# Moving the residual, the bias and the PSUM evacuation of an output convolution from VectorE to ScalarE

**Profiler page.** One profiled execution on the slowest core, in us unless ns is written; L12 is line 12 of the kernel. 1 busy time (PEld: TensorE's weight loads), 2 busy tenths in 40 slices (PEclk: granted clock), 3 DMA queues, 4 the chain that ended last, 5 costly groups with the idle time before them and its releaser, 6 DMA issues.

```text
span 5384.5 us, 93779 instructions
## 1 busy us (share of the span) xinstructions
PE 4700.4 (87%) x27996; PEld 2164.6 (40%) x27996; DVE 5108.9 (95%) x4012; ACT 3445.7 (64%) x4253; POOL 246.4 (5%) x111
## 2 busy tenths in 40 slices
PE   4888898889888898888888888888888888888887
PEld 2344343434444444344443344343444444443433
DVE  8999999999999999999999999999999999999998
ACT  6666656666566665666656666566655766566664
POOL 1000020000100002000010001100010000100001
PEclk9999999999999999999999999999999999999999
DMA  7889878888698977889778887788877898788886
GB/s 234 202 207 213 189 177 213 210 208 204 172 215 208 218 188 176 201 212 215 193 180 205 212 210 192 183 211 213 209 188 190 209 217 212 176 199 207 211 212 169
DMA packets 678175, 1084.88 MB, mean 201 GB/s; under 512 B 118208, under 2 KB 562592, under 8 KB 677792
## 3 DMA queue, kind: packets, MB, share of 16 engines
q1 hardware_dynamic: 636320, 929.92, 73.2%
q10 hardware_dynamic: 41472, 151.01, 9.8%
HBM read 625.91 MB, written 150.99 MB: 144 GB/s over the span
## 4 chain that ended last, share of the span: by engine, by line
PE 41%; issue 21%; DVE 14%; SPq 11%; DMA 7%; ACT 3%; POOL 1%; DVEq 1%; POOLq 0%; ACTq 0%
PE p_off L529 26%; PE p_out L529 15%; DMA samp_dn<-samp 7%; DVE near L701 4%; DVE near L712 3%; SPq L243 3%; DVE samp L689 2%; DVE near L726 2%; ACT near L405 1%; ACT pick L477 1%; SPq L292 1%; SPq L290 1%; SPq L304 1%; SPq L291 1%; SPq L285 1%
## 5 line engine op out<-in xcount | busy, mean ns | idle before, releaser
L529 PE MATMUL p_off<-ring,wt 128*64 128x384 f32 x18432 | 3060.7, 487 | 28.9 <-issue 21.9
L529 PE MATMUL p_out<-samp_up,wt 128*64 128x384 f32 x4608 | 1693.5, 520 | 587.6 <-DMA samp_dn<-samp 390.6
L529 PEld LDWEIGHTS p_off<-ring,wt 128*64 128x64 f32 x18432 | 1423.2, 137 | 1590.2 <-issue 1381.0
L529 PE MATMUL p_out<-samp_dn,wt 128*64 128x384 f32 x4608 | 1697.7, 521 | 0.0
L477 ACT ACTIVATE pick<-p_off,bias 128x764 f32<-128x764 f32 (+1 forms) x768 | 688.8, 897 | 1060.7 <-PE p_off L529 1060.6
L405 ACT ACTIVATE near<-ring 128x2313 f32<-128x2313 f32 x385 | 822.2, 2136 | 744.5 <-DVE samp L689 743.4
L529 PEld LDWEIGHTS p_out<-samp_up,wt 128*64 128x64 f32 x4608 | 640.5, 145 | 1544.0 <-issue 1378.3
L701 DVE COPY_PREDICATED near<-pick,ring 128x2313 f32<-128x2313 uint32 x384 | 1058.2, 2756 | 165.5 <-ACT pick L477 163.7
L479 ACT ACTIVATE shift<-p_off,bias 128x768 f32<-128x768 f32 x768 | 686.7, 894 | 0.0
L735 DVE TENSOR_TENSOR near<-ring,near 128x1544 f32<-128x1544 f32 x384 | 677.9, 1765 | 0.1
L721 DVE TENSOR_TENSOR near<-near,ring 128x1544 f32<-128x1544 f32 x384 | 676.6, 1762 | 0.1
(11 more groups left out here) (48 smaller groups left out, 590.2 us busy)
## 6 DMA issues: line engine op xcount, KB each, us to landing
ring<-in_x SPq DMA_DIRECT2D x3079, 144.0 KB, 3.8
out<-res SPq DMA_DIRECT2D x1536, 96.0 KB, 3.2
stat_in<-in_x ACTq DMA_DIRECT2D x288, 512.0 KB, 4.7
samp_up<-samp SPq DMA_DIRECT2D x384, 289.5 KB, 3.9
samp_dn<-samp SPq DMA_DIRECT2D x384, 289.5 KB, 4.7
samp_up<-samp SPq DMA_DIRECT2D x760, 48.2 KB, 4.6
samp_dn<-samp SPq DMA_DIRECT2D x760, 48.2 KB, 4.7
ring<-in_x SPq DMA_DIRECT2D x36, 512.0 KB, 4.8
```

What stands on the lines that cost most here:

```text
L529: mm = nc.tensor.matmul(dst[half * HALF:(half + 1) * HALF, g, 0:W], wt[:, conv_no, dx, :], src[:, g, dx:dx + W], start=(dx == 0), stop=(dx ...
```

**Starting point.**

| what | before |
|---|---|
| median of 3 runs | 5438.11 us (5430.02 to 5448.48) |
| profiled execution, its own time | 5386.36 us |
| its span | 5384.5 us |
| busy: VectorE (DVE), TensorE (PE), ScalarE (ACT) | 5108.9 us (95%), 4700.4 us (87%), 3445.7 us (64%) |
| L658, the evacuation on VectorE, x384 | 389.2 us, mean 1014 ns |
| L479, ScalarE reading one offset tile from PSUM, 128x768, x768 | mean 894 ns |
| VectorE's L658 waiting for the output convolution | 30.6 us in 21 waits |
| VectorE's L710 waiting for the y pick | 38.7 us in 153 waits |
| ScalarE's pick waiting for TensorE | 1060.6 us in 597 waits |
| ScalarE's lay_left waiting for L689 | 743.4 us in 383 waits |
| output convolution waiting for samp_dn | 390.6 us in 205 waits |

**Reference program.**

```python
v   = group_norm(x, 16 groups)
off = (sigmoid(conv3x3(v, w_off) + b_off) - 0.5) * 2      # 64 planes: x and y offset of each channel
samp = bilinear sample of v, every pixel moved by its offset (under one pixel, reflected at the edges)
out = x + conv3x3(samp, w_dcn) + b_dcn
```

**Change tried.** ScalarE writes residual plus bias into the PSUM tile p_out (seed). The output convolution accumulates onto it. ScalarE copies the sum to res (evacuate). VectorE's L658 is gone, and the output's bias is made on ScalarE. Evacuation of n-4 and seed of n-3 stand in ScalarE's step n, after lay_left of n and ahead of the x pick of n. For each image after the first, the small matmuls that make the output bias (output_mean) move from behind the offset convolutions of step 3 to the end of step 2. Ahead of the first step there is one extra output convolution.

```diff
 # SyncE
-                hold(sp, "sp", out_done, n + AHEAD - NX + 1 + CREDIT)
+                hold(sp, "sp", seeded, n + AHEAD - NX + 1 + CREDIT)
 # ScalarE
+            def evacuate(b, i, u):
+                n = b * STEPS + i * U + u
+                act.wait_ge(out_mm, n + 1 + CREDIT)
+                act.wait_ge(stored[u % NO], (uses(b, i, u - 2, NO) + 1) * STORED)
+                nc.scalar.activation(res[:, u % NO], p_out[:, :, 0:W], ACT.Copy).then_inc(out_done, 1)
+
+            def seed(b, i, u):
+                act.wait_ge(out_done, b * STEPS + i * U + u + CREDIT)
+                nc.scalar.activation(p_out[:, :, 0:W], ring[:, u % NX, MID, :, 1:W + 1], ACT.Identity,
+                                     bias=bias[:, 2:3]).then_inc(seeded, 1)
+
+            def output_bias(images):
+                act.wait_ge(out_bias_mm, images)
+                nc.scalar.activation(bias[:, 2:3], p_stat[:, 4 + OUTC:5 + OUTC], ACT.Identity,
+                                     bias=raw_bias[:, 2:3], scale=-1.0).then_inc(out_bias_set, 1)
...
             def step(b, i, u, s, fresh):
...
+                if not (fresh and s <= LAG):
+                    evacuate(b, i, u - LAG - 1)
                 if s == LAG and not fresh:
-                    act.wait_ge(out_mm, n - LAG + CREDIT)
                     scale_output(b + 1)
+                    act.wait_ge(seeded, n - LAG + CREDIT)
+                    output_bias(b + 1)
+                if s == LAG:
+                    act.wait_ge(out_bias_set, b + 1)
+                if not (fresh and s < LAG):
+                    seed(b, i, u - LAG)
 
                 act.wait_ge(samp_done, n - 1 + CREDIT)
                 for k in range(2):
 # TensorE
                             mm = nc.tensor.matmul(dst[half * HALF:(half + 1) * HALF, g, 0:W], wt[:, conv_no, dx, :],
-                                                  src[:, g, dx:dx + W], start=(dx == 0), stop=(dx == KW - 1))
+                                                  src[:, g, dx:dx + W], start=(dx == 0 and not onto),
+                                                  stop=(dx == KW - 1), skip_group_check=onto)
...
-                pe.wait_ge(out_done, n + CREDIT)
-                conv(p_out, OUTC, samp_up[:, a], samp_dn[:, a]).then_inc(out_mm, 1)
+                pe.wait_ge(seeded, n + 1 + CREDIT)
+                conv(p_out, OUTC, samp_up[:, a], samp_dn[:, a], onto=True).then_inc(out_mm, 1)
...
+            pe.wait_ge(tiles_ready, 3)
+            conv(p_out, OUTC, samp_up[:, 0], samp_dn[:, 0]).then_inc(out_live, 1)
...
                 offsets(b, i, u, s)
...
-                if s == LAG and not fresh:
-                    output_mean(b + 1)
                 if not (fresh and s < LAG):
                     output(b, i, u - LAG)
+                if s == LAG - 1 and not fresh:
+                    output_mean(b + 1)
 # VectorE
-                nc.vector.scalar_tensor_tensor(res[:, u % NO], p_out[:, :, 0:W], bias[:, 2:3],
-                                               ring[:, u % NX, MID, :, 1:W + 1],
-                                               ALU.add, ALU.add).then_inc(out_done, 1)
```

More of the change, by code:

```diff
@@ L173, in conv_kernel @@
         out_done = sem("out_done")
+        out_live = sem("out_live")
+        seeded = sem("seeded")
         held = {"sp": sem("sp_held"), "dve": sem("dve_held")}
@@ L448, in _ @@
             act.sem_inc(tanh_done[1], CREDIT)
+            act.sem_inc(out_done, CREDIT)
+            act.sem_inc(seeded, CREDIT)
             scale_offsets(1)
@@ L452, in _ @@
             offset_bias(1)
+            output_bias(1)
+            act.wait_ge(out_live, 1)
             lay_left(0, 0, 0, 0)
@@ L498, in _ @@
             images(act, step)
+            for late in range(U - LAG, U):
+                evacuate(B - 1, ITERS - 1, late - 1)
+                seed(B - 1, ITERS - 1, late)
+            evacuate(B - 1, ITERS - 1, U - 1)
         @block.tensor
@@ L521, in _, with conv @@
             pe.wait_ge(weights_ready, 1)
-            def conv(dst, conv_no, above, below):
+            def conv(dst, conv_no, above, below, onto=False):
                 for g in range(G):
@@ L638, in variance @@
                 nc.vector.tensor_copy(mean[:, 0:1], p_stat[:, 2:3]).then_inc(mean_ready, 1)
[L640 to L643, removed]
             partition_stats(1)
@@ L647, in _ @@
             variance(1, False)
-            output_bias(1)
             dve.sem_inc(samp_done, CREDIT)
[L651 to L657, removed]
-                nc.vector.scalar_tensor_tensor(res[:, u % NO], p_out[:, :, 0:W], bias[:, 2:3],
-                                               ring[:, u % NX, MID, :, 1:W + 1],
-                                               ALU.add, ALU.add).then_inc(out_done, 1)
             dve.wait_ge(tiles_ready, 3)
@@ L727, in sample @@
                                         ALU.mult).then_inc(v_xprod, 1)
[L728 to L733, removed]
                 dve.wait_ge(v_xprod, n + 1)
@@ L752, in _ @@
             y_lerp(last, B - 1, ITERS - 1, U - 1)
-            for late in range(U - LAG, U):
-                result(B - 1, ITERS - 1, late)
 def kernel(x, L0_conv_w_off, L0_conv_b_off, L0_conv_w_dcn, L0_conv_b_dcn):
```

**Effect.** The kernel now needs 2.0% more time.

| what | before | after |
|---|---|---|
| median | 5434.07 us (5384.70 to 5448.48, 4 runs) | 5531.01 us (5522.44 to 5546.64, 4 runs) |
| span of the profiled execution | 5384.5 us | 5534.7 us |
| VectorE busy | 5108.9 us (95%) | 4804.4 us (87%) |
| ScalarE busy | 3445.7 us (64%) | 4044.4 us (73%) |

The ratio is 1.0198, with a 95% interval of 1.0129 to 1.0267. Measured once more, beside seven runs of the kernel before (median 5413.66 us), the changed kernel took 5537.08 us, a ratio of 1.0223 (1.0150 to 1.0296). It is slower by about 2%.

The account below looks back on a forecast made before the run. VectorE was taken to bound the kernel, with the new ScalarE work lengthening its step: 269 us added, less waits of about 75, 69 and 55, plus 35 at image starts, about +105, so 5543 us, range 5450 to 5620.

Parts of the forecast that it names:

- The loss of each step: From L689 to L701, copy out and seed make the chain 5.85 us and the step 13.7 us, adding 269 us.
- Waits swallowed by it: Earlier waits absorbed by the longer step: about 75 us for the x pick, 69 at L710 and L658, 55 guessed.
- The image starts: At seven image starts TensorE's offset convolutions wait for output_mean, which waits for ScalarE's new weights: 5 us each, 35 us.
- The sum: All terms of the forecast together: about +105 us, so 5543 us.
- The strongest way to the other side: Most steps already held by samp_dn and TensorE, so VectorE's shorter step shows: about 5400 us; faster by over 0.3%: 0.12.

**Why the prediction was right.**

The main cause of the measured 2% is where the new work stands. Each step of VectorE is opened by a select (L701 before, L724 after) that needs the x pick, and ScalarE comes to the pick only after the end of VectorE's samp operation (L689, then L712) and its own copy of the left neighbour (lay_left). The copy out and the seed were put between lay_left and the pick. That made the way from samp to the select 5.72 us instead of 5.15, although VectorE had one operation less to do in it, and the undisturbed step 13.60 us instead of 13.01. With all of the work kept and only moved behind the x pick and its tanh, the kernel took 5411.1 us against 5392.9 for the kernel before, +0.3% instead of +2%. With it ahead of the pick again, except at the seven image starts, it took 5489.8 us, +2.0%. With two ScalarE operations of that size put at the same place in the kernel before, and nothing taken from VectorE, it took 5497.4 us, +1.8%.

Term by term:

- *The loss of each step.* Forecast: 5.85 us for the chain from samp to the select, 0.7 us more for the step, 269 us in all. Measured: 5.72 us, and 0.59 us between the undisturbed steps, which is 226 us over 383. The copy out took 0.79 us and not 0.9, and the seed followed it after 0.03 us and not 0.12; these two made the forecast too long.
- *Waits swallowed by it.* Forecast: 199 us, with 55 of them guessed. Measured in the traces: what the steps took beyond undisturbed ones fell from 287 to 205 us, and 54 of the 205 are new at the image starts, so 136 us were swallowed. This was over-sized.
- *The image starts.* Forecast: 5 us each, 35 in all. Measured: about 7.8 us each beyond the undisturbed 13.6, 54 in all. This term was mis-sized, and the clock is the part that was left out: TensorE had waited 8.95 us for the new weights, the granted clock was 0.52 (the 1.2 GHz level) in the window in which it went on, and the x pick came 6.85 us after the start of the offset matmuls (772.95 to 779.80), where 4.11 us is the figure of an undisturbed stretch at full clock (3037.86 to 3041.97 in the variant with everything late). That is 2.7 of the 7.8 us. The Trainium skill, TensorE: Matmul & The Clock Gate, section "Part 1: The HAM clock gate", has 1.2 GHz as the state of an idle array and 2.4 GHz as that of a busy one, and the trace agrees. With the new work ahead of the pick, and the bias matmuls ahead of the offset convolutions, at these starts alone, and everything late elsewhere, the kernel took 5451.8 us against 5411.1, 41 us more.
- *The start of the kernel.* The extra convolution ahead of the first step was not in the sum; the first samp came 3.7 us later (92.98 against 89.31).
- *The sum.* 226 - 136 + 54 + 4 = 148 us, against 150.2 us between the two spans. These terms are the difference of two traces taken apart, so that they add up is no proof of them. Between the medians it was 97 us at first, less because the profiled execution of the kernel before took 5386.4 us where its median was 5434.1, and 123 us when measured again, and the forecast was 105. The mechanism was right; that the number came so close to 97 is in part luck. The errors of the terms, -43, +63, +19 and +4 us, partly cancel, and the medians of the kernel before lay between 5392.9 and 5434.1 us from one series of runs to the next.

By place in the image (one trace each), the loss is uneven. In the middle steps, 9 to 43, the changed kernel took only 39 us more than the kernel before, 0.14 us a step; in the first nine it took 82 us more, with the 54 of the image starts in them, and in the last four 22. So in the middle most of the 0.59 us of a step goes into time that was waited away before.

The strongest way to the other side was that most steps were already held by the wait for samp_dn, the shifted copy of samp, and by TensorE, with ScalarE's two operations inside that wait. It is half right. 167 of 383 steps of the kernel before are undisturbed, and VectorE waited for the x pick in only 107, so the loss shows. But the loop behind those waits comes into force in more steps as soon as VectorE's own work gets shorter, and this is why the 389 us of L658 that VectorE was relieved of bring nothing even where ScalarE's work does not stand in the way. With the work moved behind the pick the undisturbed step was 12.22 us, yet VectorE's waits for the x pick rose from 163.7 to 456.9 us, and the mean of the middle steps was 13.86 us against 13.77 before. A loop over two steps sets them: samp, its shifted copies landing, output convolution, x offset convolution, x pick, interpolation. With that kernel's wait for the copies taken away (the output convolution reads samp itself, which leaves out the shift by a row), it took 4905.4 us, 9% under the kernel before, and 329 of 383 steps were within 0.1 us of 12.24. That the same loop sets the waits of the kernel before was not tested there; its own waits for the copies, 390.6 us in 205, and its 27.5 us for two middle steps speak for it.

The Trainium skill, Perfetto Trace Analysis, section "Identifying the Most-Contended Engine", advises to optimise the engine with the highest occupancy first. Here VectorE has the highest busy share, 95%, and no run shows a gain from relieving it while TensorE's wait for the copies stood: its busy time fell by 306 us in the best such variant, with a ratio of 1.0033. What counted was which wait ends last at the select. The same page's section "Optimization Strategy" says to look at an engine's gaps and at what it waits for in them, and that leads to it here.

It stays open why the later place is still 0.3% slower than before, and not level. In the two traces it gains 20 us in the first nine steps of the images and loses 26 us in the middle ones, where two steps take 27.7 us instead of 27.5; what makes the loop that much longer was not measured.

**What to carry to other kernels.**

Before work is moved to an engine with idle time, find the operation of that engine on which the busy engine waits, and count what would stand between its release and it. Put the new work behind that operation; here the same work had a ratio of 1.0198 ahead of it and 1.0033 behind it. And before the busiest engine is relieved, ask which loop over several steps is just short of binding: with 167 of 383 steps undisturbed and the rest spread above, its share of 95% promised more than it had to give.

**What the runs showed of the hardware that had not been expected.**

- After a single wait of 8.95 us of TensorE the granted clock was 0.52, and the 48 offset matmuls behind it took 10.68 us instead of 7.94.
- The copy from PSUM to SBUF without a bias took 0.79 us for 128x768 on ScalarE, and the one from SBUF to PSUM with a bias from a tile 0.91; the tanh that reads PSUM with a bias took 0.89.
- The mean rate of the transfers was not their limit: at 201 GB/s and with waits for them in 244 steps the kernel with the work behind the pick looked bound by transfers, and with the same transfers and no wait for the copies on TensorE they went at 221 GB/s in 4905 us.
